# Four projections of an attention kernel: each fp32 product as one plain fp32 matmul in place of three matmuls on rounded parts

**Trace summary.** The page is one execution under the profiler, slowest core; times in us unless marked ns, Lnnn a source line. Parts: engine busy times, 40 slices in busy tenths (PEclk is TensorE's granted clock), DMA queues, the critical chain, the costliest instruction groups (busy, mean ns, idle before and its releaser), DMA issues.

```text
span 923.9 us, 35614 instructions
## 1 busy us (share of the span) xinstructions
PE 906.3 (98%) x12568; PEld 816.6 (88%) x12568; DVE 672.6 (73%) x1155; ACT 724.5 (78%) x1413; POOL 474.8 (51%) x518
## 2 busy tenths in 40 slices
PE   8799999999999999999999999999999999999996
PEld 7799989998998998999899898899989989899995
DVE  4477777777767777777777777777777777777764
ACT  5578878887887887788788788778878878887885
POOL 4355554554555555455455545545555554554551
PEclk9899999999999999999999999999999999999998
DMA  9798988988998898888889889889889988988835
GB/s 146 142 194 186 197 182 194 186 181 190 191 186 182 194 185 181 193 187 183 188 192 185 183 194 186 181 192 189 184 185 193 185 182 193 187 181 191 185 105 149
DMA packets 703128, 168.42 MB, mean 182 GB/s; under 512 B 538752, under 2 KB 703104, under 8 KB 703104
## 3 DMA queue, kind: packets, MB, share of 16 engines
q1 hardware_dynamic: 701616, 167.76, 86.5%
q10 hardware_dynamic: 1488, 0.33, 0.2%
HBM read 67.37 MB, written 67.11 MB: 146 GB/s over the span
## 4 chain that ended last, share of the span: by engine, by line
PE 96%; SPq 3%; DMA 1%; ACT 0%; issue 0%; DVE 0%
PE s_ps L252 15%; PE att_ps L269 14%; PE prod L234 13%; PE prod L239 13%; PE prod L235 13%; PE t_ps L221 9%; PE t_ps L223 6%; PE t_ps L222 6%; PE pt_ps L280 6%; SPq L154 2%; DMA v_swapped<-ev 1%; SPq L160 0%; SPq L171 0%; ACT y_out L356 0%; DVE y_pre L434 0%
## 5 line engine op out<-in xcount | busy, mean ns | idle before, releaser
L475 POOL TENSOR_TENSOR xt_lo<-xt,xt_hi 128x512 fp32r<-128x512 f32 x255 | 327.7, 1285 | 364.8 <-ACT xt_hi L331 364.8
L239 PE MATMUL prod<-w_hi,xt_lo 128*128 128x256 f32 x1024 | 288.8, 282 | 4.7 <-DMA v_swapped<-ev 4.7
L337 ACT COPY t_sb<-t_ps 128x512 f32<-128x512 f32 x256 | 150.4, 587 | 178.9 <-PE t_ps L223 178.9
L234 PE MATMUL prod<-w_hi,xt_hi 128*128 128x256 f32 x1024 | 289.4, 283 | 0.0
L235 PE MATMUL prod<-w_lo,xt_hi 128*128 128x256 f32 x1024 | 288.5, 282 | 0.0
L343 ACT COPY ev<-prod 128x512 f32<-128x512 f32 x512 | 275.7, 594 | 6.0 <-PE prod L239 5.5
L405 DVE TENSOR_REDUCE row_max<-s_ps 128x8 f32<-128x512 f32 x128 | 88.5, 692 | 217.5 <-PE s_ps L252 217.5
L234 PEld LDWEIGHTS prod<-w_hi,xt_hi 128*128 128x128 f32 x1024 | 193.8, 189 | 23.0 <-ACT ev L343 0.4
L235 PEld LDWEIGHTS prod<-w_lo,xt_hi 128*128 128x128 f32 x1024 | 194.0, 189 | 6.3
L239 PEld LDWEIGHTS prod<-w_hi,xt_lo 128*128 128x128 f32 x1024 | 194.5, 190 | 4.9 <-issue 4.9
L482 POOL TENSOR_TENSOR p_norm<-probs,row_inv 128x256 f32<-128x256 f32 x256 | 151.5, 612 | 73.2 <-DVE row_inv L422 73.2
(11 more groups left out here) (33 smaller groups left out, 871.7 us busy)
## 6 DMA issues: line engine op xcount, KB each, us to landing
out_dram<-y_out SPq DMA_DIRECT2D x128, 512.0 KB, 3.4
x_in<-in_r_x_dram SPq DMA_DIRECT2D x508, 128.0 KB, 3.0
v_swapped<-ev SPq DMA_DIRECT2D x256, 128.0 KB, 2.4
x_in<-in_r_x_dram SPq DMA_DIRECT2D x6, 64.0 KB, 2.9
x_in<-in_r_x_dram ACTq DMA_DIRECT2D x2, 64.0 KB, 2.3
w_in<-in_L_rec_Wk_dram ACTq DMA_DIRECT2D x1, 64.0 KB, 2.1
w_in<-in_L_rec_Wq_dram SPq DMA_DIRECT2D x1, 64.0 KB, 2.3
w_in<-in_L_rec_Wr_dram ACTq DMA_DIRECT2D x1, 64.0 KB, 2.8
```

The costliest lines, as they stand in the source:

```text
L234: pe.matmul(prod[:, h, e], xh, w_hi[:], start=True, stop=False)
L239: last = pe.matmul(prod[:, h, e], xl, w_hi[:], start=False, stop=True)
L475: pool.tensor_tensor(xt_lo[:, r, c], xt[:, r, c], xt_hi[:, r, c], ALU.subtract).then_inc(xt_lo_ready, 1)
```

**Starting point.**

- time, median of 3: 922.19 us (921.62 to 923.29)
- profiled execution, its own time: 925.75 us
- its span: 923.9 us
- busy: PE, PEld: 906.3 us (98%), 816.6 us (88%)
- busy: DVE, ACT, POOL: 672.6 us (73%), 724.5 us (78%), 474.8 us (51%)
- DMA queue q1, share of 16 engines: 86.5%
- mean granted TensorE clock: 0.993 of full
- chain of waits that ended last: PE 96%, SPq 3%, DMA 1%

**Reference program.**

```python
def f(x, Wq, Wk, Wv, Wr):            # x (2048, 64, 128), W (128, 128)
    q, k = x @ Wq, x @ Wk
    v, r = x @ Wv, x @ Wr
    alphas = softmax(einsum('bme,bne->bmn', q, k), axis=2)
    return relu(r + einsum('bmn,bne->bme', alphas, v))
```

**Modification.**

`xt_hi`, `xt_lo` and the splits of the weights and of G go away, with their instructions on ScalarE, GpSimd and VectorE and their semaphores. Each sum of three matmuls becomes one matmul on the fp32 tiles. `t_ps` has one PSUM bank for each of the two chunks, so the t of a chunk waits only for the copy of the t of the same chunk one pair earlier. VectorE's transpose now waits for `prod_ready` in place of `xt_lo_ready`.

```diff
-        t_ps = ps("t_ps", [P, N])
+        t_ps = ps("t_ps", [P, C, N])
...
             def project_t(n, r, c):
-                pe.wait_ge(xt_lo_ready, n * C + c + 1)
-                if past(n, 1) or c:
-                    pe.wait_ge(t_copied, n * C + c)
-                else:
-                    pe.wait_ge(g_lo_ready, 1)
-                xh, xl = xt_hi[:, r, c], xt_lo[:, r, c]
-                pe.matmul(t_ps[:], g_hi[:], xh, start=True, stop=False)
-                pe.matmul(t_ps[:], g_lo[:], xh, start=False, stop=False)
-                pe.matmul(t_ps[:], g_hi[:], xl, start=False, stop=True).then_inc(t_ready, 1)
+                pe.wait_ge(xt_ready, n * C + c + 1)
+                if past(n, 1):
+                    pe.wait_ge(t_copied, n * C + c - 1)
+                elif c == 0:
+                    pe.wait_ge(g_copied, 1)
+                pe.matmul(t_ps[:, c], g[:], xt[:, r, c], start=True, stop=True).then_inc(t_ready, 1)
 
             def product(n, r, c, quarters=None):
...
-                        xh, xl = xt_hi[:, r, c, t * P:(t + 1) * P], xt_lo[:, r, c, t * P:(t + 1) * P]
-                        pe.matmul(prod[:, h, e], xh, w_hi[:], start=True, stop=False)
-                        pe.matmul(prod[:, h, e], xh, w_lo[:], start=False, stop=False)
                         if quarters and t == T - 1:
 
                             quarters()
-                        last = pe.matmul(prod[:, h, e], xl, w_hi[:], start=False, stop=True)
+                        last = pe.matmul(prod[:, h, e], xt[:, r, c, t * P:(t + 1) * P],
+                                         w_in[:, 2:4, :].rearrange("p a b -> p (a b)"), start=True, stop=True)
...
-            def round_x(n, r, c):
-                act.wait_ge(xt_ready, n * C + c + 1)
-                if past(n, R):
-                    act.wait_ge(prod_ready, ((n - R) * C + c) * 2 + 2)
-                act.copy(xt_hi[:, r, c], xt[:, r, c]).then_inc(xt_hi_ready, 1)
-
...
-                act.copy(t_sb[:, r % 2, c], t_ps[:]).then_inc(t_copied, 1)
+                act.copy(t_sb[:, r % 2, c], t_ps[:, c]).then_inc(t_copied, 1)
...
                 if past(n, R):
-                    dve.wait_ge(xt_lo_ready, (n - R) * C + c + 1)
+                    dve.wait_ge(prod_ready, ((n - R) * C + c) * 2 + 2)
                     dve.wait_ge(s_ready, (n - R) * 2 + 2)
...
-            def rest_of_x(n, r, c):
-                pool.wait_ge(xt_hi_ready, n * C + c + 1)
-                pool.tensor_tensor(xt_lo[:, r, c], xt[:, r, c], xt_hi[:, r, c], ALU.subtract).then_inc(xt_lo_ready, 1)
-
```

More of the change, by code:

```diff
@@ L24, in recommender_self_attention @@
     fp32 = mybir.dt.float32
-    fp32r = mybir.dt.float32r
     ALU = mybir.AluOpType
@@ L58, in recommender_self_attention @@
         w_t = sb("w_t", [P, 2, D])
[L59 to L62, removed]
+        g = sb("g", [P, D])
         ident = sb("ident", [P, P])
@@ L66, in recommender_self_attention @@
         xt = sb("xt", [P, R, C, N])
-        xt_hi = sb("xt_hi", [P, R, C, N], fp32r)
-        xt_lo = sb("xt_lo", [P, R, C, N], fp32r)
         t_sb = sb("t_sb", [P, 2, C, N])
@@ L95, in recommender_self_attention @@
         g_ready = sem("g_ready")
[L96 to L99, removed]
+        g_copied = sem("g_copied")
         x_first = sem("x_first")
@@ L105, in recommender_self_attention @@
         xt_ready = sem("xt_ready")
-        xt_hi_ready = sem("xt_hi_ready")
-        xt_lo_ready = sem("xt_lo_ready")
         t_ready = sem("t_ready")
@@ L210, in _ @@
             pe.wait_ge(w_t_copied, 1)
-            pe.matmul(t_ps[:, 0:D], w_t[:, 1, :], w_t[:, 0, :], start=True, stop=True).then_inc(g_ready, 1)
+            pe.matmul(t_ps[:, 0, 0:D], w_t[:, 1, :], w_t[:, 0, :], start=True, stop=True).then_inc(g_ready, 1)
             keep_warm(4)
             def project_t(n, r, c):
-                pe.wait_ge(xt_lo_ready, n * C + c + 1)
-                if past(n, 1) or c:
-                    pe.wait_ge(t_copied, n * C + c)
-                else:
-                    pe.wait_ge(g_lo_ready, 1)
-                xh, xl = xt_hi[:, r, c], xt_lo[:, r, c]
-                pe.matmul(t_ps[:], g_hi[:], xh, start=True, stop=False)
-                pe.matmul(t_ps[:], g_lo[:], xh, start=False, stop=False)
-                pe.matmul(t_ps[:], g_hi[:], xl, start=False, stop=True).then_inc(t_ready, 1)
+                pe.wait_ge(xt_ready, n * C + c + 1)
[4 more added lines that the diff above has]
+                pe.matmul(t_ps[:, c], g[:], xt[:, r, c], start=True, stop=True).then_inc(t_ready, 1)
             def product(n, r, c, quarters=None):
@@ L229, in product @@
                     elif h == 0:
-                        pe.wait_ge(w_lo_ready, 1)
+                        pe.wait_ge(rv_loaded, 32)
                     for e in range(2):
                         t = 2 * h + e
-                        xh, xl = xt_hi[:, r, c, t * P:(t + 1) * P], xt_lo[:, r, c, t * P:(t + 1) * P]
-                        pe.matmul(prod[:, h, e], xh, w_hi[:], start=True, stop=False)
-                        pe.matmul(prod[:, h, e], xh, w_lo[:], start=False, stop=False)
                         if quarters and t == T - 1:
                             quarters()
-                        last = pe.matmul(prod[:, h, e], xl, w_hi[:], start=False, stop=True)
+                        last = pe.matmul(prod[:, h, e], xt[:, r, c, t * P:(t + 1) * P],
+                                         w_in[:, 2:4, :].rearrange("p a b -> p (a b)"), start=True, stop=True)
                     last.then_inc(prod_ready, 1)
@@ L357, in rectify @@
                                y_pre[:, r % 2, c].rearrange("p e (h d) -> p e h d", h=2), ACT.Relu).then_inc(y_ready, 1)
-            round_x(0, 0, 0)
             act.wait_ge(g_ready, 1)
[L361 to L364, removed]
+            act.copy(g[:], t_ps[:, 0, 0:D]).then_inc(g_copied, 1)
             def step(n, k, r):
@@ L370, in step @@
                     exponentials(n, r)
-                if exists(n + 2):
-                    round_x(n + 2, (r + 2) % R, 0)
                 for h in range(2):
@@ L379, in step @@
                     copy_t(n + 1, (r + 1) % R, 1)
-                if exists(n + 2):
-                    round_x(n + 2, (r + 2) % R, 1)
                 if exists(n):
@@ L437, in _ @@
             transpose_x(0, 0, 0, 0)
[L438 to L441, removed]
             transpose_x(0, 0, 0, 1)
-            dve.wait_ge(w_hi_ready, 1)
-            dve.tensor_tensor(w_lo[:], w_in[:, 2:4, :].rearrange("p a b -> p (a b)"), w_hi[:], ALU.subtract)\
-               .then_inc(w_lo_ready, 1)
             def step(n, k, r):
@@ L484, in normalise @@
                 last.then_inc(p_ready, 1)
-            pool.wait_ge(xt_lo_ready, 1)
-            rest_of_x(0, 0, 1)
             def step(n, k, r):
-                if exists(n + 2):
-                    rest_of_x(n + 2, (r + 2) % R, 0)
                 if exists(n):
                     normalise(n, r)
-                if exists(n + 2):
-                    rest_of_x(n + 2, (r + 2) % R, 1)
             run(pool, step, -1, PAIRS)
```

**Predicted.** TensorE was taken to bound the kernel, at 96% of the chain; 82 to 92 us more for products and 18 to 23 us for t, together 100 to 115 us on 923.9 us, gave 1026 us, between 1006 and 1055 us.

**Outcome.** Run time went up by 12.6%.

| | before | after |
|---|---|---|
| time, median | 921.98 us (921.62 to 923.29, 4 runs) | 1039.08 us (1036.12 to 1039.73, 4 runs) |
| ratio | | 1.1261 (1.1236 to 1.1286) |

What follows compares the result with a forecast made beforehand.

Steps and rivals of the forecast that it cites:

- the relief of the other engines: Rounding on ScalarE (157.9 us) and the rest on GpSimd (327.7 us) go away, but run beside TensorE.
- TensorE bounds the kernel: TensorE is 96% of the chain of waits; 60% of the span lies in the matmuls that the change replaces.
- The price of a plain matmul: On TensorE, read from the attention: 0.43 to 0.44 us for a product, 0.86 to 0.88 us for a t.
- The rival: Array quarters overlap only two by two: plain product 0.22 us, t 0.44 us, end some 820 us; faster had chance 0.05.
- The products' term: Products on TensorE: 0.08 to 0.09 us more on each of 1024, 82 to 92 us in all.
- The term of t: The t matmuls on TensorE: 0.07 to 0.09 us more on each of 256, 18 to 23 us in all.
- a short wait for the rounding: t's short wait for the work on ScalarE and GpSimd, taken to be already within the 0.79 us of t.

**Why the prediction was right, and where its sum was off.**

The main cause of the outcome: TensorE is the chain, and a plain fp32 matmul keeps the array longer than the three rounded ones it replaces. A product of 256 columns takes 0.4325 us in place of 0.357, 1024 times, and a t of 512 columns about 0.16 us more (both parts of a pair together 0.32 us), 256 times. With the matmuls exchanged but the other engines' rounding work and the single bank of t left in place, the kernel took 1037.15 us, against 1039.08 us for the whole change and 922 before.

The forecast was 1026 us, from 82 to 92 us more for the products and 18 to 23 us more for t, with nothing for the relief of the other engines.

**That TensorE bounds the kernel and that the relief of the others is worth nothing: right.** ScalarE lost 84 us of busy time and GpSimd 322 us, and with nearly all of it put back the time did not rise. It had been called off the path because TensorE was 96% of the chain.

**The price of a plain matmul: right.** It was read from the attention, where groups of four plain matmuls of 128 columns, each on a quarter of the array, start 0.22 us apart; if the four overlap entirely, one takes 0.22 us. That gave 0.43 to 0.44 us for a product and 0.86 to 0.88 us for t; the trace shows 0.4325 and 0.86. The rival, that the quarters overlap only two by two and the kernel ends at some 820 us, needed 0.22 us for a product.

**The products' term, 82 to 92 us: too large.** With the products alone exchanged the kernel took 996.36 us, 73.7 us more than before. The price before was taken from rounded shares of the chain, 0.352 us; the spacing of starts has 0.357 us, and 0.0755 us x 1024 is 77 us.

**The term of t, 18 to 23 us: the step that failed.** With t alone exchanged the kernel took 960.30 us, 37.6 us more. The forecast compared the bare stream of a plain t, 0.86 to 0.88 us, with the 0.79 us that t took before, and counted a short wait for the rounding into that 0.79, which would go with the rounding. It was no such wait. Before, the three rounded t matmuls started 0.23 to 0.24 us apart, some 0.70 us in all, and the rest of the 0.79 us, nearly 0.10 us, was a delay at the start behind another stage. The weight loads stood idle ahead of t for 22.8 us in 126 times before and for 22.0 us in 127 times after, when there was no rounding to wait for. The plain t pays the delay as well: 0.96 us behind the attention, and 0.86 us behind the transposes, where it starts 0.08 us later than before. When a product was put between the attention and t, the four products took 1.83 us in place of 1.73 and t 0.86 in place of 0.96, with the time unchanged at 1038.37 us. So the delay stays with the place behind the attention and is no wait for data; like for like, t costs 0.15 to 0.17 us more, not 0.07 to 0.09.

That the sum came close is in part luck: the term of t was 15 to 20 us too small, that of the products 8 to 18 us too large, and the two nearly cancel. Measured alone they give 73.7 + 37.6 = 111.3 us, within the 100 to 115 us that were added up. The forecast of 1026 us took 104 of these, less than their middle, and fell 13 us short of 1039. Beside the same runs of the kernel before (922.67 us), the kernel with both exchanged and the rounding left in place took 114.5 us more, so the two parts together cost 3 us more than the sum of each alone. About 2 us of that are in the pair (on average 7.60 and 7.31 us with one part exchanged, 0.90 us over 7.01 in sum; 7.92 us with both, 0.92 over it); the rest is within the spread of the runs, and so are the 2 us from there to the whole change.

**What to carry to other kernels.**

On an engine that is nearly the whole chain, price a change by the spacing of starts of like instructions, before and after, and leave work on other engines out of the sum until a run or a wait says otherwise. When a stage's time holds a gap besides its stream, ask what the gap belongs to: here a gap of 0.10 us behind the attention stayed when the instructions behind it were exchanged, though the view of waits had put it down to the rounding. Compare such a gap with that of a run that has nothing to wait for. A price for an instruction can sometimes be read elsewhere in the same trace, here from the plain matmuls of the attention. And where the terms of a sum are off in opposite directions, a good total does not vouch for them: measure each alone.

**What the runs showed of the hardware.**

A rounded matmul of 256 columns starts 0.119 us after the one before it and one of 512 columns 0.23 to 0.24 us, while a plain matmul, with its two records and two weight loads, takes 0.4325 and 0.86 us. Both kinds take about twice the time for twice the columns, so the columns pace them and not the weight loads, whose number stays the same. Worked out from these, a quarter of a plain matmul is 0.108 and 0.215 us: shorter than one rounded matmul of as many columns, by some 7 to 10%. So the plain product is not four thirds of the rounded one but 0.4325 / 0.357 = 1.21 times it, and with a fourth rounded matmul added a product took 0.478 us and the kernel 1039.72 us. Why the rounded one is slower per column no run here shows.
